# Load order, a half-size rope table and five all-ones products in an eight-core attention and expert kernel

## The chip, the cores and the metric

The kernel runs on one Trainium2 chip, on 8 cores, four on each of its two dies (cores 0 to 3 are die 0, cores 4 to 7 are die 1). No core talks to another. The metric is device time in microseconds (us) of one execution, which is that of the slowest core; lower is better.

## The reference

`x` is 4 batches of 256 tokens of width 128. A perceiver block attends from the normed tokens (the latents) to the context and to themselves, with a rotary embedding (rope) on the context's keys, and a mixture of 8 experts (top 2) follows.

```python
x = x + tanh(g_xattn) * attn(ctx_1024, layernorm(x))     # 8 heads of 64
    # xn = LN(ctx), ln = LN(latents);  q = ln @ Wq * 64**-0.5
    # k = concat(rope(xn @ Wk), ln @ Wk);  v = concat(xn @ Wv, ln @ Wv)
    # out = softmax(q @ k.T) @ v @ Wo
x = x + tanh(g_ffn) * moe(layernorm(x))
    # route = softmax(z @ Wr + br), top 2 of 8, renormed
    # sum_e route_e * (relu(z @ W1[e] + b1[e]) @ W2[e] + b2[e])
```

All tensors are float32.

## The kernel before

A core owns 128 of the 1024 output rows: half a batch. Each engine has its own instruction list, written by hand, and each step waits for semaphores that other engines or DMAs raise. Nothing is scheduled by a program.

**Loads.** SyncE issues all DMAs on one queue in this order (L249 to L260): context tokens, the batch's tokens, `small` (128 x 62: router weights, affine scales, gates, biases), `qk[0]`, `qk[1]` (key and query weights of head pairs 0 and 1, 128 x 256 each), the rope table (128 x 512: cosines and signed sines for 256 positions), `qk[2]`, `qk[3]`, the value and output weights, eight expert weights of 512 KB, and `b2`.

**Start.** TensorE (PE) runs 21 products of an all-ones bf16 tile `warm` (`keep_warm`, L346 to L350, 256 columns each) while the tokens land. VectorE (DVE) and ScalarE (ACT) norm them. PE transposes the normed tokens (L386, L390, with three more all-ones products between the two), and ACT (L539, which waits for `small`) and DVE (L691) bring them back as `keys_t`, with the affine scale of the norm.

**Projections.** For each head pair p, `project_context(p)` (L276) is one float32 product of 256 columns, as is `project_latents(p)` (L281); `project_queries(p)` (L286) is one of 128 columns, two for p = 0, one of them with weights turned by halves, which GpSimd (POOL) copies at L835. The trace shows a float32 product as two matmul records. PE's order is context 0, queries 0 and 1, context 1, latents 0 and 1, two transposes (L298), context 2, queries 2 and 3, context 3. DVE multiplies each context projection by the rope table (`rope_products`, L585, order 1, 0, 2, 3) once `kc_ok[p]` and `ld_rope` have come. POOL then turns the sine half by four copies of 32 x 256 and adds (`turn_keys`, L826), for pairs 1, 2, 3; pair 0 needs no turn, its scores use the turned queries instead.

**The rest.** Scores (L301), softmax (max on DVE, exp on ACT), transposes of the probabilities (L328), the weighing of the keys by three products each (`three`, L270), output projection (L344), a second norm, routing, and the experts (up L363, down L377), of which PE has 8 times 8 products.

PSUM has eight banks of 512 float32 columns. The key projections write the first 256 columns of their bank.

Of the kernel before, what the change touches and what calls it, by code (L numbers as in the profile page):

```python
# [11 lines left out]
P = 128  # L12
# [9 lines left out]
HEAD_DIM = 64  # L22
# [30 lines left out]
def flamingo_kernel(nc, dims, tokens_in, small_in, rope_in, qk_in, wvo_in, b2_in, w12_in, out):  # L53
# [10 lines left out]
    with ExitStack() as ctx:  # L64
# [105 lines left out]
        ld_ctx, ld_x, ld_small, ld_rope, ld_wvo, ld_b2 = (sem(f"ld_{n}") for n in ("ctx", "x", "small", "rope", "wvo", "b2"))  # L170
        ld_qk = [sem(f"ld_qk{p}") for p in range(NP)]
        ones_ok = sem("ones_ok")
        turned_ok = sem("turned_ok")
        shifted_ok = sem("shifted_ok")
        turn_added = sem("turn_added")
# [71 lines left out]
        @block.sync  # L247
        def _(sp):
            sp.dma_start(tokens[:, 0:QT, :], tokens_in[:, 0:QT, :]).then_inc(ld_ctx, 16)  # L249
            sp.dma_start(tokens[:, QT:KT, :], tokens_in[:, QT:KT, :]).then_inc(ld_x, 16)  # L250
            sp.dma_start(small[:], small_in).then_inc(ld_small, 16)
            sp.dma_start(qk[0][:, KEY:TURNED], qk_in[:, 0]).then_inc(ld_qk[0], 16)
            sp.dma_start(qk[1][:, KEY:TURNED], qk_in[:, 1]).then_inc(ld_qk[1], 16)
            sp.dma_start(rope[:], rope_in).then_inc(ld_rope, 16)
            for p in range(2, NP):
                sp.dma_start(qk[p][:, KEY:TURNED], qk_in[:, p]).then_inc(ld_qk[p], 16)
            sp.dma_start(wvo_raw[:], wvo_in).then_inc(ld_wvo, 16)
            for e in range(E):
                sp.dma_start(w12[:, e, :], w12_in[e]).then_inc(ld_w12[e], 16)
            sp.dma_start(b2[:], b2_in).then_inc(ld_b2, 16)  # L260

            sp.wait_ge(expert_added, E)
            sp.dma_start(out, y_acc[:]).then_inc(stored, 16)
            sp.wait_ge(stored, 16)

        @block.tensor
        def _(pe):
            T = nc.tensor

            def three(dst, lhs, rhs, start, stop):  # L270
# [2 lines left out]
                T.matmul(dst, lhs[0], rhs[1], start=False, stop=False)  # L273
                return T.matmul(dst, lhs[1], rhs[0], start=False, stop=stop)  # L274

            def project_context(p):  # L276
                pe.wait_ge(ld_qk[p], 16)
                pe.wait_ge(ctx_t_ok, QT)
                T.matmul(key_ctx_banks[p][:, 0:S], qk[p][:, KEY, :], keys_t[:, CONTEXT], start=True, stop=True).then_inc(kc_ok[p], 1)  # L279

            def project_latents(p):  # L281
                pe.wait_ge(ld_qk[p], 16)
                pe.wait_ge(lat_t_ok, QT)
                T.matmul(key_lat_banks[p][:, 0:S], qk[p][:, KEY, :], keys_t[:, LATENTS], start=True, stop=True).then_inc(kl_ok[p], 1)  # L284

            def project_queries(p):  # L286
# [295 lines left out]
        def _(dve):  # L582
            V = nc.vector

            def rope_products(p):  # L585
                dve.wait_ge(kc_ok[p], 1)
                dve.wait_ge(ld_rope, 16)
                projected = key_ctx_banks[p][:, 0:S].rearrange("p (a s) -> p a s", a=1).broadcast_to([P, 2, S])
                V.tensor_tensor(k_parts[:, p], projected, rope[:], ALU.mult).then_inc(rope_ok[p], 1)  # L589

# [223 lines left out]
        @block.gpsimd  # L814
        def _(pool):
            G = nc.gpsimd

            G.memset(warm[:], 1.0).then_inc(warm_ok, 1)  # L818
            G.memset(ones[:], 1.0).then_inc(ones_ok, 1)
            pool.wait_ge(ones_ok, 1)  # L820
            G.affine_select(ident, ones[:], pattern=[[-1, P]], compare_op=ALU.is_equal, fill=0.0, base=0,
                            channel_multiplier=1).then_inc(ident_ok, 1)
            def by_halves(w):
                return w.rearrange("p (h t c) -> p h t c", h=2, t=2)

            def turn_keys(p, n):  # L826
                pool.wait_ge(rope_ok[p], 1)
                for block in range(4):
                    own, other = (slice(b * HEAD_DIM // 2, (b + 1) * HEAD_DIM // 2) for b in (block, block ^ 1))
                    G.tensor_copy(k_shifted[own, p, :], k_parts[other, p, 1, :]).then_inc(shifted_ok, 1)  # L830
                pool.wait_ge(shifted_ok, 4 * n)
                G.tensor_tensor(k_all[:, p, CONTEXT], k_parts[:, p, 0, :], k_shifted[:, p, :], ALU.add).then_inc(turn_added, 1)

            pool.wait_ge(ld_qk[0], 16)
            G.tensor_copy(by_halves(qk[0][:, TURNED]), by_halves(qk[0][:, QUERY])[:, :, ::-1, :]).then_inc(turned_ok, 1)  # L835
            pool.wait_ge(turned_ok, 1)
            turn_keys(1, 1)
            pool.wait_ge(turn_added, 1)
            turn_keys(2, 2)
            pool.wait_ge(turn_added, 2)  # L840
            turn_keys(3, 3)


            bias = Steps(pool, bias_step)
            pool.wait_ge(ld_b2, 16)
            pool.wait_ge(r_w_ok, 1)
            bias(G.tensor_tensor(b2_parts[:], b2[:], r_w[:].rearrange("p (e o) -> p e o", o=1).broadcast_to([P, E, D]), ALU.mult))  # L847
            half = E // 2
            while half:
                bias.wait()  # L850
                bias(G.tensor_tensor(b2_parts[:, 0:half], b2_parts[:, 0:half], b2_parts[:, half:2 * half], ALU.add))
                half //= 2
            assert bias.n == BIAS_STEPS
# [47 lines left out]
```

## Time and profile before

| | us |
|---|---|
| median of 3 runs | 55.82 (55.67 to 56.18) |
| the profiled execution | 55.57 |
| its span on the slowest core (core 7) | 53.8 |
| its span on the core of the page (core 5) | 53.6 |
| median span of die 0, of die 1 | 48.8, 53.7 |

Busy on core 5, of 53.6 us: PE 49.8 (93%), weight loads 43.8 (82%, beside the products), DVE 32.0 (60%), ACT 27.7 (52%), POOL 12.4 (23%). A span runs from a core's first to its last instruction; the execution's time is some 1.8 us longer than the longest span. The granted clock is the share of the full TensorE clock (2.4 GHz) that the chip let through; matmul ends are modelled, so a busy PE can hide short waits.

### The profile page before, as it was taken

What the parts mean: (1) busy time and instruction counts of PE and PEld (TensorE: products, weight loads), DVE (VectorE), ACT (ScalarE), POOL (GpSimd) and SP (SyncE); (2) the same over time, 40 slices, a digit from 0 to 9 for tenths busy, and PEclk for the clock granted to TensorE, in tenths of its full rate; (3) what the DMA queues carried; (4) which work ended last, traced back from release to release, by engine and by line L of the source; (5) the groups of instructions that cost most, each with busy time, mean ns of one, the idle gap of its engine ahead of it and who ended that gap; (6) DMA issues with size and microseconds to landing.
All of it is one profiled execution on the core that took longest, in us unless ns stands there. A gap on an engine that the chain in (4) does not pass through costs nothing.

```text
span 53.6 us, 1025 instructions; the slowest of 8 cores (48.4 to 53.8 us)
## 1 busy us (share of the span) xinstructions
PE 49.8 (93%) x338; PEld 43.8 (82%) x338; DVE 32.0 (60%) x101; ACT 27.7 (52%) x80; POOL 12.4 (23%) x27
## 2 busy tenths in 40 slices
PE   2999899999999999999999999999999999999920
PEld 1766689977776449999999987999999999999900
DVE  0069546896985799778495088649988420213420
ACT  3713593720899458799823202005999825627000
POOL 4100200788888000000000000000000999300000
PEclk9999999998888888888888888888888888888887
DMA  0467958999999989984000000000000000000001
GB/s 0 138 146 140 272 123 226 269 281 315 312 373 330 339 281 398 269 321 183 28 0 0 0 12 0 0 0 0 0 0 0 0 0 0 0 0 0 0 0 49
DMA packets 2740, 6.44 MB, mean 120 GB/s; under 512 B 432, under 2 KB 1328, under 8 KB 2736
## 3 DMA queue, kind: packets, MB, share of 16 engines
q1 hardware_dynamic: 2736, 6.39, 39.6%
q8 instruction: 2, 0.03, 0.3%
q14 instruction: 2, 0.02, 0.1%
HBM read 6.32 MB, written 0.07 MB: 119 GB/s over the span
## 4 chain that ended last, share of the span: by engine, by line
PE 92%; ACT 1%; DVE 1%; issue 1%; POOL 0%; POOLq 0%
PE bank L363 17%; PE bank L377 16%; PE bank L349 10%; PE bank L328 8%; PE bank L308 6%; PE bank L344 4%; PE bank L274 4%; PE bank L284 4%; PE bank L273 4%; PE bank L272 4%; PE bank L279 3%; PE bank L292 2%; PE bank L322 2%; ACT keys_t L539 1%; PE bank L298 1%; PE bank L312 1%
## 5 line engine op out<-in xcount | busy, mean ns | idle before, releaser
L377 PE MATMUL bank<-w,hidden 128*128 128x128 f32 x64 | 9.4, 308 | 0.0
L377 PEld LDWEIGHTS bank<-w,hidden 128*128 128x128 f32 x64 | 9.0, 223 | 0.0
L508 ACT ACTIVATE probs<-bank,neg_max 128x512 f32<-128x512 f32 x8 | 5.4, 684 | 3.9 <-DVE neg_max L593 3.9
L847 POOL TENSOR_TENSOR b_parts<-b,r_w 128x1024 f32<-128x1024 f32 x1 | 1.9, 1896 | 24.0 <-DVE r_w L798 24.0
L527 ACT ACTIVATE hidden<-bank,small 128x128 f32<-128x128 f32 x20 | 5.7, 364 | 3.1 <-PE bank L377 3.1
L349 PE MATMUL bank<-warm 128*128 128x256 bf16 x30 | 6.3, 380 | 1.1 <-POOL warm L818 1.1
L807 DVE SCALAR_TENSOR_TENSOR y_acc<-bank,r_w,y_acc 128x128 f32<-128x128 f32 x7 | 2.5, 351 | 7.0 <-PE bank L377 6.9
L363 PE MATMUL bank<-z_t,w 128*128 128x128 f32 x40 | 6.2, 308 | 0.0
L349 PEld LDWEIGHTS bank<-warm 128*128 128x128 bf16 x30 | 3.9, 132 | 2.4 <-POOL warm L818 1.1
L363 PEld LDWEIGHTS bank<-z_t,w 128*128 128x128 f32 x40 | 5.8, 223 | 0.0
L604 DVE TENSOR_TENSOR pt_lo<-bank,pt_hi 128x512 fp32r<-128x512 f32 x8 | 5.4, 686 | 0.6 <-ACT pt_hi L513 0.6
L830 POOL COPY k_shifted<-k_parts 32x256 f32<-32x256 f32 x12 | 4.7, 393 | 4.3 <-DVE k_parts L589 3.6
L593 DVE TENSOR_REDUCE neg_max<-bank 128x1 f32<-128x512 f32 x8 | 5.2, 684 | 0.8 <-PE bank L316 0.5
L527 ACT ACTIVATE hidden<-up_scaled,small 128x128 f32<-128x128 f32 x12 | 3.7, 387 | 3.6 <-DVE up_scaled L735 3.6
L272 PE MATMUL bank<-pt_hi,keys_hi 128*128 128x256 f32 x16 | 5.2, 328 | 0.0
L328 PEld LDWEIGHTS bank<-ident,probs 128*128 128x128 f32 x32 | 4.2, 156 | 1.1 <-issue 0.9
L513 ACT ACTIVATE pt_hi<-bank 128x512 fp32r<-128x512 f32 x8 | 4.8, 598 | 0.5 <-PE bank L328 0.4
L328 PE MATMUL bank<-ident,probs 128*128 128x128 f32 x32 | 4.9, 307 | 0.0
L274 PE MATMUL bank<-pt_hi,keys_lo 128*128 128x256 f32 x16 | 4.9, 305 | 0.0
L273 PE MATMUL bank<-pt_lo,keys_hi 128*128 128x256 f32 x16 | 4.9, 304 | 0.0
L363 PE MATMUL bank<-centred_t,w 128*128 128x128 f32 x24 | 3.8, 316 | 0.0
L308 PE MATMUL bank<-k_all,queries 64*128 64x512 f32 x12 | 3.6, 715 | 0.0
(111 smaller groups left out, 82.2 us busy)
## 6 DMA issues: line engine op xcount, KB each, us to landing
w<-in_w SPq DMA_DIRECT2D x8, 512.0 KB, 12.5
qk<-in_qk SPq DMA_DIRECT2D x4, 128.0 KB, 4.3
wvo_raw<-in_wvo SPq DMA_DIRECT2D x1, 512.0 KB, 7.1
b<-in_b SPq DMA_DIRECT2D x1, 512.0 KB, 15.9
tokens<-in_tokens SPq DMA_DIRECT2D x2, 128.0 KB, 2.3
rope<-in_rope SPq DMA_DIRECT2D x1, 256.0 KB, 3.6
out_x<-y_acc SPq DMA_DIRECT2D x1, 64.0 KB, 1.6
small<-in_small SPq DMA_DIRECT2D x1, 31.0 KB, 3.5
```

The source lines that it names most:

```text
L272: T.matmul(dst, lhs[0], rhs[0], start=start, stop=False)
L273: T.matmul(dst, lhs[0], rhs[1], start=False, stop=False)
L274: return T.matmul(dst, lhs[1], rhs[0], start=False, stop=stop)
L308: T.matmul(sims[:], queries[rows(c), p + 1, :], k_all[rows(c), p, :], start=True, stop=True).then_inc(sim_ok[p], 1)
L328: last = T.transpose(turn_banks[h][:, tile(kt)], probs[:, h, tile(kt)], ident)
L349: T.matmul(dst[:, tile(0, 2)].rearrange("p (t q) -> p t q", q=P), warm[:], warm[:].rearrange("p (t q) -> p t q", t=1).broadcast_to([P, 2, ...
L363: last = T.matmul(up_banks[e % len(up_banks)][:, tile(t)], w12[:, e, tile(t)], (centred_t if e < EARLY else z_t)[:], start=True, stop=True)
L377: last = T.matmul(down_banks[e % len(down_banks)][:, 0:D], hidden[:, e % HIDDEN, t, :], w12[:, e, H + t * D:H + (t + 1) * D], start=t == 0 ...
L508: A.activation(probs[:, h, :], score_banks[h][:], ACT.Exp, bias=neg_max[:, h:h + 1], accum_out=sums[:, h:h + 1]).then_inc(exp_ok[h], 1)
L527: A.activation(hidden[:, e % HIDDEN, t, :], up_scaled[:, e, t, :] if e < EARLY else up_banks[e % len(up_banks)][:, tile(t)], ACT.Relu, bia ...
L593: V.tensor_reduce(neg_max[:, h:h + 1], score_banks[h][:], AX.X, ALU.max, negate=True).then_inc(max_ok[h], 1)
L604: V.tensor_tensor(pt_lo[:, h // 2, :, h % 2, :], turn_banks[h][:].rearrange("p (k q) -> p k q", k=KT), pt_hi[:, h // 2, :, h % 2, :], ALU. ...
```

## The change

- SyncE loads `qk[0]` ahead of `small`.
- The rope table comes from memory with 64 partitions instead of 128 (its lower 64 rows equal its upper 64). POOL copies it to the other 64 partitions after `ld_rope`, behind its copy of the turned weights and ahead of `turn_keys(1)`. A semaphore `rope_spread` tells of it, and `rope_products` waits for it too.
- `spacer` is one all-ones bf16 product of 256 columns into the unused upper half of the bank that the next product writes. One stands ahead of each of context 1, latents 0, latents 1, context 2 and context 3. Nobody reads them.

```diff
--- before.py
+++ after.py
@@ -170,6 +170,7 @@
         ld_ctx, ld_x, ld_small, ld_rope, ld_wvo, ld_b2 = (sem(f"ld_{n}") for n in ("ctx", "x", "small", "rope", "wvo", "b2"))
         ld_qk = [sem(f"ld_qk{p}") for p in range(NP)]
         ones_ok = sem("ones_ok")
+        rope_spread = sem("rope_spread")
         turned_ok = sem("turned_ok")
         shifted_ok = sem("shifted_ok")
         turn_added = sem("turn_added")
@@ -248,10 +249,10 @@
         def _(sp):
             sp.dma_start(tokens[:, 0:QT, :], tokens_in[:, 0:QT, :]).then_inc(ld_ctx, 16)
             sp.dma_start(tokens[:, QT:KT, :], tokens_in[:, QT:KT, :]).then_inc(ld_x, 16)
+            sp.dma_start(qk[0][:, KEY:TURNED], qk_in[:, 0]).then_inc(ld_qk[0], 16)
             sp.dma_start(small[:], small_in).then_inc(ld_small, 16)
-            sp.dma_start(qk[0][:, KEY:TURNED], qk_in[:, 0]).then_inc(ld_qk[0], 16)
             sp.dma_start(qk[1][:, KEY:TURNED], qk_in[:, 1]).then_inc(ld_qk[1], 16)
-            sp.dma_start(rope[:], rope_in).then_inc(ld_rope, 16)
+            sp.dma_start(rope[0:HEAD_DIM], rope_in).then_inc(ld_rope, 16)
             for p in range(2, NP):
                 sp.dma_start(qk[p][:, KEY:TURNED], qk_in[:, p]).then_inc(ld_qk[p], 16)
             sp.dma_start(wvo_raw[:], wvo_in).then_inc(ld_wvo, 16)
@@ -273,14 +274,21 @@
                 T.matmul(dst, lhs[0], rhs[1], start=False, stop=False)
                 return T.matmul(dst, lhs[1], rhs[0], start=False, stop=stop)
 
+            def spacer(dst):
+                T.matmul(dst[:, S:2 * S], warm[:], warm[:].rearrange("p (t q) -> p t q", t=1).broadcast_to([P, 2, P]), start=True, stop=True)
+
             def project_context(p):
                 pe.wait_ge(ld_qk[p], 16)
                 pe.wait_ge(ctx_t_ok, QT)
+                if p:
+                    spacer(key_ctx_banks[p])
                 T.matmul(key_ctx_banks[p][:, 0:S], qk[p][:, KEY, :], keys_t[:, CONTEXT], start=True, stop=True).then_inc(kc_ok[p], 1)
 
             def project_latents(p):
                 pe.wait_ge(ld_qk[p], 16)
                 pe.wait_ge(lat_t_ok, QT)
+                if p < 2:
+                    spacer(key_lat_banks[p])
                 T.matmul(key_lat_banks[p][:, 0:S], qk[p][:, KEY, :], keys_t[:, LATENTS], start=True, stop=True).then_inc(kl_ok[p], 1)
 
             def project_queries(p):
@@ -585,6 +593,7 @@
             def rope_products(p):
                 dve.wait_ge(kc_ok[p], 1)
                 dve.wait_ge(ld_rope, 16)
+                dve.wait_ge(rope_spread, 1)
                 projected = key_ctx_banks[p][:, 0:S].rearrange("p (a s) -> p a s", a=1).broadcast_to([P, 2, S])
                 V.tensor_tensor(k_parts[:, p], projected, rope[:], ALU.mult).then_inc(rope_ok[p], 1)
 
@@ -834,6 +843,9 @@
             pool.wait_ge(ld_qk[0], 16)
             G.tensor_copy(by_halves(qk[0][:, TURNED]), by_halves(qk[0][:, QUERY])[:, :, ::-1, :]).then_inc(turned_ok, 1)
             pool.wait_ge(turned_ok, 1)
+            pool.wait_ge(ld_rope, 16)
+            G.tensor_copy(rope[HEAD_DIM:P], rope[0:HEAD_DIM]).then_inc(rope_spread, 1)
+            pool.wait_ge(rope_spread, 1)
             turn_keys(1, 1)
             pool.wait_ge(turn_added, 1)
             turn_keys(2, 2)
@@ -880,7 +892,7 @@
                                   across(_np.arange(E, 0, -1, dtype=_np.float32), E), across(g["g_xattn"], 1), across(g["g_ffn"], 1),
                                   g["gamma_x"][:, None], g["beta_x"][:, None], g["gamma_l"][:, None], g["beta_l"][:, None],
                                   g["b1"].reshape(-1, P).T], axis=1),
-        "rope": rope,
+        "rope": rope[:HEAD_DIM],
         "qk": _np.stack([Wk.reshape(D, -1, P), g["Wq"].reshape(D, -1, P)], axis=2),
         "wvo": _np.stack([by_rows(Wv.T), by_rows(g["Wo"])], axis=2),
         "b2": _np.broadcast_to(g["b2"], (P, E, D)),
```

On PE, from the first transposes of the keys to the first scores, the kernel before has (`keys_t` are the normed tokens, `bank` is PSUM; L279 is a context projection, L284 latents, L292 queries, L298 transposes, L312 the first scores):

```order
5 L298 MATMUL bank<-ident,keys_t 128x128 x2
6 L279 MATMUL bank<-keys_t,qk 128x256
7 L292 MATMUL bank<-keys_t,qk 128x128 x3
8 L279 MATMUL bank<-keys_t,qk 128x256
9 L284 MATMUL bank<-keys_t,qk 128x256 x2
10 L298 MATMUL bank<-ident,keys_t 128x128 x2
11 L279 MATMUL bank<-keys_t,qk 128x256
12 L292 MATMUL bank<-keys_t,qk 128x128 x2
13 L279 MATMUL bank<-keys_t,qk 128x256
14 L312 MATMUL bank<-k_all,queries 128x256 x2
```

The same place on PE after the change, where the lines are those of the changed file (L278 is the spacer, L285 a context projection, L292 latents, L300 queries, L306 transposes):

```order
7 L300 MATMUL bank<-keys_t,qk 128x128 x3
8 L278 MATMUL bank<-warm 128x256
9 L285 MATMUL bank<-keys_t,qk 128x256
10 L278 MATMUL bank<-warm 128x256
11 L292 MATMUL bank<-keys_t,qk 128x256
12 L278 MATMUL bank<-warm 128x256
13 L292 MATMUL bank<-keys_t,qk 128x256
14 L306 MATMUL bank<-ident,keys_t 128x128 x2
15 L278 MATMUL bank<-warm 128x256
16 L285 MATMUL bank<-keys_t,qk 128x256
17 L300 MATMUL bank<-keys_t,qk 128x128 x2
18 L278 MATMUL bank<-warm 128x256
19 L285 MATMUL bank<-keys_t,qk 128x256
```

Five single products were put in; the order of the others is as before. On POOL, between the copy of the turned weights (L835 before, L844 now) and the first turn of the keys, the changed kernel has one more copy, of 64 partitions by 512:

```order
9 L830 AFFINE_SELECT ident<-ones 128x128
10 L844 COPY qk<-qk 128x128
11 L847 COPY rope<-rope 64x512
12 L839 COPY k_shifted<-k_parts 32x256 x4
13 L841 TENSOR_TENSOR k_all<-k_parts,k_shifted 128x256
```

The turns of the keys stand behind it in POOL's list, as they were.

## Rows read from the trace of the kernel before

**Rows 1.** The page: span and busy time by engine, core 5.

```profile
span 53.6 us, 1025 instructions; the slowest of 8 cores (48.4 to 53.8 us)
...
PE 49.8 (93%) x338; PEld 43.8 (82%) x338; DVE 32.0 (60%) x101; ACT 27.7 (52%) x80; POOL 12.4 (23%) x27
```

**Rows 2.** Spans and granted clocks of cores and dies.

```profile
core 7: 53.8 us, clock 0.853
die 0 (median of its cores): 48.8 us, clock 1.000
die 1 (median of its cores): 53.7 us, clock 0.853
```

**Rows 3.** Windows, core 5: PE, PEld, DVE, ACT, POOL busy; clock; DMA share; GB/s.

```profile
9.50:11.75 2.25, 2.25 (x17) 1.82 (x17) 2.02 (x6) 1.32 (x4) 1.84 (x5) 1.00 0.99 269
11.75:12.25 0.50, 0.50 (x8) 0.45 (x6) 0.50 (x2) 0.00 (x0) 0.46 (x1) 0.86 0.83 320
12.25:20.00 7.75, 7.75 (x50) 4.89 (x47) 6.23 (x13) 5.09 (x13) 4.59 (x10) 0.81 1.00 325
```

**Rows 4.** The same view, core 0, from the second norm to the end.

```profile
32.00:46.50 14.50, 14.28 (x128) 14.09 (x127) 8.55 (x34) 9.10 (x33) 4.34 (x4) 1.00 0.00 0
```

**Rows 5.** The chain that ended last, core 5: start, length, what.

```profile
8.35 0.43 PE bank L279 x2
8.79 0.86 PE bank L284 x4
...
10.74 0.43 PE bank L279 x2
11.18 0.63 PE bank L312 x4
...
31.63 0.40 PE bank L349 x3
```

**Rows 6.** Timeline, core 5: start, length, instruction, idle before it and its releaser.

```profile
5.74 0.29 POOL L835 COPY qk<-qk 128x128 f32<-128x128 f32 x1 [4.22 <-DMA qk<-in_qk]
5.79 0.49 PE L349 MATMUL bank<-warm 128*128 128x256 bf16 x3
5.95 0.81 ACT L539 ACTIVATE keys_t<-bank,small 128x128 f32<-128x128 f32 x2 [1.10 <-PE bank L386]
...
6.12 0.38 PE L390 MATMUL bank<-ident,normed 128*128 128x128 f32 x2
...
8.82 1.29 DVE L589 TENSOR_TENSOR k_parts<-bank,rope 128x512 f32<-128x512 f32 x2
...
9.65 1.75 POOL L830 COPY k_shifted<-k_parts 32x256 f32<-32x256 f32 x4 [3.62 <-DVE k_parts L589]
```

**Rows 7.** Line L349, core 5: weight loads, ns min/median/max.

```profile
L349 PEld LDWEIGHTS bank<-warm x30: 98/147/147, 1.1 to 32.9; 128*128 128x128 bf16 x30
```

**Rows 8.** Tile `small`, core 5: issue, and time from issue to landing.

```profile
L251 SPq DMA_DIRECT2D small<-in_small x1: 422/422/422, 1.7 to 1.7; - x1
...
DMA to landing us min/median/max: 3.5/3.5/3.5
```

**Rows 9.** Tile `small`, core 1: what its readers sat idle for.

```profile
  DMA small<-in_small: 0.5, 1
```

**Rows 10.** Tile `rope`, core 5: issue, and time from issue to landing.

```profile
L254 SPq DMA_DIRECT2D rope<-in_rope x1: 429/429/429, 3.1 to 3.1; - x1
...
DMA to landing us min/median/max: 3.6/3.6/3.6
```

**Rows 11.** Tile `rope`, core 3: what its readers sat idle for.

```profile
  DMA rope<-in_rope: 0.3, 1
```

**Rows 12.** Groups by form, POOL, core 5: busy us, mean ns, idle before.

```profile
L830 POOL COPY k_shifted<-k_parts 32x256 f32<-32x256 f32 x12 | 4.7, 393 | 4.3 <-DVE k_parts L589 3.6
...
L851 POOL TENSOR_TENSOR b_parts<-b_parts 128x512 f32<-128x512 f32 x1 | 1.3, 1267 | 0.1
...
L835 POOL COPY qk<-qk 128x128 f32<-128x128 f32 x1 | 0.3, 289 | 4.2 <-DMA qk<-in_qk 4.2
```

## The prediction

> **What bounds the kernel now.** I read the page first. TensorE (PE) is busy for 49.8 of the 53.6 us of core 5, and VectorE, the next, for 32.0 [rows 1]. The view of the cores comes second, and it splits the chip in two: the cores of die 0 have a median span of 48.8 us at a granted clock of 1.000, those of die 1 53.7 us at 0.853, with core 7 the longest at 53.8 [rows 2]. The program is the same on all of them, so 4.9 us of the time hang on the clock of one die. The windows show where it falls: core 5 has 1.00 up to 11.75 us, 0.86 in the next half microsecond and 0.81 from then on, that is 0.81 of 2.4 GHz; PE had been busy without a gap in the window before, and the DMA share was 0.99 [rows 3]. On core 0 the clock is still 1.00 in the experts' stage, at 32 to 46.5 us, in which PE is busy for 14.28 of 14.50 us [rows 4]. So a full load of PE alone doesn't bring the clock down on that die.
>
> The chain of waits says what sets the end on die 1. In the stage of the change it runs through PE without a hole: context 1 at 8.35 for 0.43 us, latents 0 and 1 at 8.79 for 0.86, context 3 at 10.74 for 0.43, and the first scores at 11.18 [rows 5]. VectorE and GpSimd only follow there: the rope products begin at 8.82, and GpSimd's turning of the keys at 9.65, after 3.62 us of idle time that ended with a rope product [rows 6]. What is put into PE's list between 7 and 11 us is paid in full on die 1, and a DMA or a GpSimd step there is paid only when its slack is gone.
>
> **The five all-ones products.** None is in this place before, but the same product runs elsewhere. On core 5, three take 0.40 us on the chain at 31.63 [rows 5], 0.133 each at a clock of 0.81 [rows 3], so 0.108 at the full clock. At the full clock, three begin at 5.79 and the transposes behind them at 6.12 [rows 6]: 0.11 each. That price supposes that both weight loads are hidden, its own below the product ahead and that of the key projection below it. The weight load has a median of 0.147 us [rows 7]; were it wholly exposed each time, a spacer would cost 0.108 + 0.147 = 0.255. The bounds are thus 0.54 and 1.27 us for five, not below nothing, since they depend on no data and cover no wait in a stream that has no hole. I take 0.11 each, 0.55 us, the row of three in a row, because ahead of each spacer stands a product at least as long as its weight load.
>
> Is a part of it given back by slack further on? On die 1 I see none: the chain stays on PE. What it does to the clock is a second term. If the fall comes at the same moment as before, 0.55 us of work that ran ahead of it now runs behind it. The price of a microsecond at the lower clock is 4.9 us [rows 2] over the 42 us from 11.75 to 53.7, 0.117 us, and that makes 0.06. If the fall moves along with the work, it is nothing. I take 0.06.
>
> **Weights ahead of `small`.** On core 5 `small` lands 3.5 us after its issue at 1.7, so at 5.2 [rows 8]. Its reader, ScalarE's L539, begins at 5.95 and had waited for PE's transpose, while `qk[0]` was there at 5.74, when GpSimd began to copy it [rows 6]. The two loads change places, and before the change both had landed at 5.74. So I expect the later of them at about 5.74 again, 0.2 us ahead of its need: cost nothing, gain nothing. The cover is thin. If 128 KB in front put `small` back by more than 0.75 us, L539 is late, with the transposes to tokens and all projections behind it, one for one. On core 1 `small` already ended an idle time of 0.5 us [rows 9]; there the exchange may cost up to 0.5, but core 1 is on die 0, which has 4.9 us to spare as long as die 1 sets the time. `qk[0]` comes earlier, and nobody on the chain waits for it, so that brings nothing.
>
> **Half the rope table and GpSimd's copy.** On core 5 the table lands 3.6 us after its issue at 3.1, at 6.7 [rows 10]; half of it lands no later. No copy of 512 columns is in the trace. Those of GpSimd take 0.289 us for 128 columns and 0.393 for 256, so 0.104 more for 128 columns and some 0.60 for 512; the upper bound is a two-input operation of 512 columns, 1.267 [rows 12]. The table is whole at 7.3 to 8.0, and the first rope product begins at 8.82 [rows 6], or 8.93 behind one spacer: hidden by 0.9 to 1.6 us. GpSimd has nothing else to do in that time, since it idles until 9.65. Behind the waiting copy stand the turns of keys 1 to 3, which need a rope product anyhow. On core 3 the load was late, and the rope product waited for it for 0.3 us [rows 11]; there the load comes earlier and the copy takes that back, a matter of some tenths, again on die 0. The 128 KB that are no longer read let `qk[2]`, `qk[3]` and the expert weights come earlier, and on die 1 the chain has no wait for a DMA. So this edit is worth nothing on die 1.
>
> **The sum.** 55.57 (the profiled execution) + 0.55 + 0.06 + 0 + 0 = 56.18 us. The profiled execution lies 0.25 below the median of the runs, 55.82, so the median after should be 55.82 + 0.61 = 56.43, rounded 56.4. A measurement of this kernel can tell about 1% from no change, 0.56 us: the forecast stands on that line.
>
> **Rivals.** *First: die 1 keeps its clock.* On core 5 the fall comes 5.6 us after the start of the last transposes of normed tokens at 6.12 [rows 6], and PE's products between the two are all float32 and of live data. The spacers take a place of 0.55 us among them, so PE is on live data for some 10% less of that stretch. What speaks for it: die 0 runs the same program at 1.00 to the end [rows 2, 4], so the two dies lie on either side of a line, and the change is put where die 1 crosses it. Against it: the runs of before lie within 1.1% of this profiled execution (55.57 to 56.18), so the clock seems to fall each time, by some margin, and long dense stages are yet to come. Then the slowest core would be at 48.8 + 0.55 = 49.35, with 1.77 around the span and the 0.25 to the median 51.4 us: faster by 8%. It decides from the point at which the fall is put off for good.
>
> The Trainium skill (TensorE: Matmul & The Clock Gate, Part 1) has a rule for this: a peak-current limiter takes a whole die to 13/16 of the clock when its cores run dense products, depending on the data, and all-ones operands don't trip it. The trace agrees as to the level, 0.81 [rows 3], and as to the die: the median of die 1 is 0.853 over the span, that of die 0 1.000 [rows 2]. Whether five all-ones products among the projections are enough, no row shows. By that rule the sum could come out at this rival's time.
>
> *Second: the fall is only put off.* Each microsecond at the full clock gives back 0.117, so 4.7 us pay for the spacers. A fall at 16 to 30 us makes 55.9 to 54.3. That the scores after 12 us work on one head's 64 rows at a time speaks for some delay, the steady time of the runs against a long one.
>
> *Third: the spacers or `small` cost more.* With all weight loads exposed it is 55.82 + 1.27 + 0.15 = 57.2; with `small` late by 0.5 it is 56.4 + 0.5 = 56.9. The thin cover of 0.2 us speaks for it, and the smooth row of three products against it.
>
> *Fourth: the loads gain.* They would if a DMA stood in die 1's chain; none does, so I give it no share of its own.
>
> **How the numbers follow.** The forecast (clock falls as before, cheap spacers) gets 0.45, with a range of its own of 55.9 to 56.9; die 1 keeps its clock 0.30; the fall is put off 0.12; more expensive 0.13. Faster by over 1%: 0.30 and half of 0.12, 0.36. Slower by over 1%: 0.13 and somewhat over half of 0.45, 0.38. Within 1%: the rest, 0.26. The range must reach to the first rival, since the others hold only 0.70 together: 51.1 to 56.9. It leaves out the expensive end and the edges of the other cases.
>
> **What would show it.** Right: on core 5 the granted clock falls between 11.5 and 12.5 us again; five more matmuls in PE's list, each some 0.11 us between its neighbours on the chain; first scores at 11.7 instead of 11.18; L539 still waits for PE's transpose and not for `small`; the rope copy of 0.6 us ends before 8.2; rope products begin at 8.9. Wrong: a clock of 1.00 on both dies (first rival), a fall after 14 us (second), ScalarE's idle time before the keys ended by the load of `small`, or VectorE's by GpSimd's copy (third).

## The result, and the profile after

| | before | changed |
|---|---|---|
| median of 10 runs, us | 55.99 | 53.75 |
| lowest and highest, us | 55.47 to 58.25 | 50.60 to 56.46 |
| profiled execution, us | 55.57 | 50.85 |

The executions of the changed kernel fall into two groups, 50.6 to 51.9 us and 55.6 to 56.5 us, five of the ten timed runs in each. The kernel before has only the second. So the median of 53.75 stands between two heaps and describes no execution. Where no core lost its clock, the ratio to the kernel before is 0.906 (95% interval 0.896 to 0.916). An execution belongs to the one group or the other by whether some core's granted clock falls to 0.81. In half of the executions no core lost it, as the first rival had it; in the other half at least one pair of cores did, where the forecast had a whole die.

The page and the view of the cores of the changed kernel, where all eight keep 1.000:

```profile
span 49.1 us, 1037 instructions; the slowest of 8 cores (48.0 to 49.1 us)
...
PE 44.9 (91%) x343; PEld 39.1 (80%) x343; DVE 31.8 (65%) x101; ACT 27.3 (56%) x80; POOL 13.0 (26%) x28
```

```profile
core 3: 49.1 us, clock 1.000
...
core 5: 48.4 us, clock 1.000
...
die 0 (median of its cores): 48.6 us, clock 1.000
die 1 (median of its cores): 48.6 us, clock 1.000
```

Against [rows 2], the span of die 1 went from 53.7 to 48.6 us. Five matmuls were added (338 to 343) and PE's busy time fell from 49.8 us on core 5 [rows 1] to 44.9 on core 3, the core of this page, and 44.6 on core 5: the same work and five products more, at a higher clock. The windows of core 5, columns as in [rows 3]:

```profile
9.50:11.75 2.25, 2.25 (x16) 1.75 (x16) 1.69 (x4) 1.32 (x4) 1.82 (x5) 1.00 0.95 233
11.75:12.25 0.50, 0.50 (x6) 0.46 (x8) 0.50 (x3) 0.00 (x0) 0.48 (x1) 1.00 0.92 295
12.25:20.00 7.75, 7.75 (x62) 5.36 (x59) 7.13 (x14) 5.65 (x15) 4.59 (x10) 1.00 1.03 323
```

PE is as full as before in all three and the DMAs are as busy; only the clock's column differs, 1.00 in place of 0.86 and 0.81. In the last stretch 62 matmuls ran where 50 did. The chain of waits of core 5, start and length in us:

```profile
8.27 0.11 PE bank L278
8.38 0.43 PE bank L285 x2
8.81 0.11 PE bank L278
8.92 0.43 PE bank L292 x2
...
11.21 0.43 PE bank L285 x2
11.65 0.63 PE bank L320 x4
```

A spacer (L278) takes 0.11 us and stands on the chain in full; the first scores start at 11.65, against 11.18 in [rows 5]. GpSimd's copy of the table, by form, and the rope products in core 5's timeline:

```profile
L847 POOL COPY rope<-rope 64x512 f32<-64x512 f32 x1 | 0.6, 607 | 3.2 <-DMA rope<-in_rope 3.2
```

```profile
7.70 0.61 POOL L847 COPY rope<-rope 64x512 f32<-64x512 f32 x1 [3.20 <-DMA rope<-in_rope]
...
8.85 0.69 DVE L598 TENSOR_TENSOR k_parts<-bank,rope 128x512 f32<-128x512 f32 x1 [0.25 <-PE bank L285]
```

The copy ends at 8.31, 0.5 us ahead of its reader, which waited for PE and not for it. `small` is another matter. The tile view of core 3, readers' idle time and time to landing (issue at 2.2):

```profile
  DMA small<-in_small: 1.6, 1
...
DMA to landing us min/median/max: 4.4/4.4/4.4
```

There it landed at 6.6, behind its need, and core 3 is the slowest core of this execution. On core 7 it ended an idle time of 1.4 us.

What the five products cost at the full clock shows on core 2, which kept 1.00 in both profiled executions and began its first context projection at 7.17 before and 7.18 after. These starts are those of the timeline, up to 0.2 us ahead of the chain's. The first scores came 0.56 us later (11.20, then 11.76), but the experts' first product only 0.12 us later, before and after:

```profile
31.04 1.61 PE L363 MATMUL bank<-centred_t,w 128*128 128x128 f32 x12
```

```profile
31.16 1.60 PE L371 MATMUL bank<-centred_t,w 128*128 128x128 f32 x12
```

At the full clock the chain of the kernel before runs through GpSimd's three turns of the keys (lines of core 2: the rope product that starts them, the end of the third turn, and the scores that wait for it):

```profile
8.91 0.70 DVE k_parts L589
...
16.80 0.74 POOL k_all L832
17.54 0.14 issue
17.68 1.13 PE bank L308 x4
```

The turns start with the product of context 1, and only one spacer stands ahead of that. The chain of the changed kernel on core 2 stays on PE: the other four spacers fill time in which PE had slack. On die 1 before, at 0.81 from 12 us on, PE is the slower of the two, and the chain is PE's [rows 5].

### The profile page after: what moved, and what is told of

Its sections match the earlier page's. It is cut to its first block, busy times and chain, and to the rows that moved or that the text cites. A ratio compares the mean times of both kernels' runs of the same rounds, so it can differ in the third digit from the quotient of the medians.

```text
span 49.1 us, 1037 instructions; the slowest of 8 cores (48.0 to 49.1 us)
## 1 busy us (share of the span) xinstructions
PE 44.9 (91%) x343; PEld 39.1 (80%) x343; DVE 31.8 (65%) x101; ACT 27.3 (56%) x80; POOL 13.0 (26%) x28
## 4 chain that ended last, share of the span: by engine, by line
PE 80%; DMA 9%; SPq 2%; ACT 2%; issue 1%; DVE 1%
PE bank L371 15%; PE bank L385 15%; DMA small<-in_small 9%; PE bank L336 7%; PE bank L316 6%; PE bank L352 4%; PE bank L273 4%; PE bank L292 4%; PE bank L275 4%; PE bank L274 4%; PE bank L285 4%; PE bank L300 2%; PE bank L330 2%; ACT keys_t L547 2%; PE bank L306 1%; PE bank L357 1%
## 5 line engine op out<-in xcount | busy, mean ns | idle before, releaser
L385 PE MATMUL bank<-w,hidden 128*128 128x128 f32 x64 | 8.0, 275 | 0.0
L385 PEld LDWEIGHTS bank<-w,hidden 128*128 128x128 f32 x64 | 7.5, 192 | 0.0
L371 PE MATMUL bank<-z_t,w 128*128 128x128 f32 x40 | 5.3, 275 | 0.0
L371 PEld LDWEIGHTS bank<-z_t,w 128*128 128x128 f32 x40 | 4.9, 192 | 0.0
L336 PEld LDWEIGHTS bank<-ident,probs 128*128 128x128 f32 x32 | 3.6, 141 | 0.9 <-issue 0.8
L336 PE MATMUL bank<-ident,probs 128*128 128x128 f32 x32 | 4.2, 275 | 0.0
L371 PE MATMUL bank<-centred_t,w 128*128 128x128 f32 x24 | 3.2, 283 | 0.0
L525 ACT ACTIVATE u_t<-bank 128x128 f32<-128x128 f32 x8 | 1.9, 280 | 2.4 <-PE bank L275 2.3
## 6 DMA issues: line engine op xcount, KB each, us to landing
w<-in_w SPq DMA_DIRECT2D x8, 512.0 KB, 11.5
```

The source lines that it names most:

```text
L336: last = T.transpose(turn_banks[h][:, tile(kt)], probs[:, h, tile(kt)], ident)
L371: last = T.matmul(up_banks[e % len(up_banks)][:, tile(t)], w12[:, e, tile(t)], (centred_t if e < EARLY else z_t)[:], start=True, stop=True)
L385: last = T.matmul(down_banks[e % len(down_banks)][:, 0:D], hidden[:, e % HIDDEN, t, :], w12[:, e, H + t * D:H + (t + 1) * D], start=t == 0 ...
```

## Experiments

Theory A is that the all-ones products keep the clock because they interrupt the work on live data ahead of the point at which it falls. Rivals: the loads do it (B); only the place beside each live product counts (C); the later start of what follows does it (D). I count pairs of cores, since in every execution the cores 0 and 1, 2 and 3, 4 and 5, 6 and 7 fell or stayed together, and call a pair fallen when the lower mean clock of its two cores is under 0.9. The runs were made on five chips, A to E here, each with the kernel before beside them, and the chips differ a lot; only rows of one chip are compared. The pairs of one execution are not independent, so small differences of the counts prove nothing. The executions of the result above stand apart, as their chip is not on record: 7 of 48 pairs of the changed kernel fell there, in twelve executions.

| chip | kernel | median us | runs | fallen pairs |
|---|---|---|---|---|
| A | before | 56.03 | 17 | 54 of 68 |
| A | spacers_only | 56.10 | 6 | 5 of 24 |
| A | loads_only | 56.17 | 12 | 46 of 48 |
| A | live_spacers | 56.93 | 6 | 24 of 24 |
| A | ten_spacers | 52.14 | 6 | 1 of 24 |
| B | before | 55.49 | 11 | 14 of 44 |
| B | lumped | 51.12 | 6 | 0 of 24 |
| B | idle_gap | 51.37 | 6 | 0 of 24 |
| B | late_five | 56.81 | 8 | 19 of 32 |
| B | ten_single | 51.54 | 6 | 0 of 24 |
| C | before | 55.88 | 23 | 84 of 92 |
| C | changed_again | 56.48 | 13 | 49 of 52 |
| C | longer_start | 56.45 | 12 | 47 of 48 |
| C | short_gap | 55.65 | 11 | 24 of 44 |
| C | gap_old_loads | 55.86 | 8 | 12 of 32 |
| D | before | 55.74 | 7 | 23 of 28 |
| D | changed_third | 56.19 | 6 | 12 of 24 |
| D | gap_again | 51.39 | 4 | 0 of 16 |
| D | gap_and_four | 51.60 | 4 | 0 of 16 |
| D | two_gaps | 51.84 | 5 | 1 of 20 |
| E | before | 55.79 | 7 | 12 of 28 |
| E | lumped_old_loads | 51.12 | 4 | 0 of 16 |
| E | spread_old_loads | 50.74 | 4 | 0 of 16 |

One fallen pair makes the execution slow, so a kernel with 5 of 24 can still have a slow median (four of its six executions held at least one).

**Which of the edits (chip A).** The five products alone, on the kernel before:

```diff
+                if p:
+                    spacer(key_ctx_banks[p])
...
+                if p < 2:
+                    spacer(key_lat_banks[p])
```

> The kernel before plus the five all-ones products, loads as before. If the quiet products are what lets die 1 keep its clock (theory A), this does what the whole change did: a good part of its executions, about half, have a granted clock of 1.00 on all eight cores and take 50.6 to 51.6 us, the others about 56.2. If the load order and the half-size rope table are the cause (theory B), every execution has the fall on some core of die 1 near 12 us and takes 56.2 to 56.6, 0.55 us more than before for the five products.

The share of fallen pairs went from 54 of 68 to 5 of 24, and two executions had none, at 50.9 and 51.3 us; the others took 56.0 to 56.3. The reverse, the loads without the five:

```diff
-                if p:
-                    spacer(key_ctx_banks[p])
...
-                if p < 2:
-                    spacer(key_lat_banks[p])
```

> The changed kernel without the five products: qk[0] ahead of small, half the rope table and GpSimd's copy of it stay. Theory A: the clock falls as in the kernel before, in every execution or nearly, and the time is 55.6 to 56.2 us. Theory B: about half of the executions keep 1.00 everywhere and take 50.1 to 51.1 us.

Its ratio to the kernel before is 0.997 (0.992 to 1.003), and 46 of 48 pairs fell. Rival B is out. The loads seem even to favour the fall (46 of 48 against 54 of 68; below, late_five shows 19 of 32 against 14 of 44), but that is not settled by these counts.

What the loads do is to make `small` late. In the eleven profiled executions with the changed loads it landed 2.6 to 6.0 us after its issue and ended an idle time on 19 of 88 cores; in the nine with the old ones, 2.0 to 3.8 us and 1 of 72. The latest of loads_only is core 5, where PE then stood idle for 1.81 us ahead of its first projections:

```profile
  DMA small<-in_small: 3.7, 2
```

```profile
8.38 0.44 PE L299 MATMUL bank<-ident,keys_t 128*128 128x128 f32 x2 [1.81 <-ACT keys_t L540]
```

```profile
12.75:13.00 0.25, 0.25 (x2) 0.24 (x4) 0.25 (x1) 0.00 (x0) 0.21 (x1) 0.89 1.09 393
13.00:20.00 7.00, 7.00 (x48) 4.98 (x46) 5.64 (x12) 4.42 (x11) 5.31 (x11) 0.81 1.01 324
```

This speaks against rival D: the first context projection began at 8.65 us, against 7.09 on core 5 before, after an idle time longer than the gaps tried below, and the core fell all the same, at 12.8 us. An idle time ahead of the projections does not do what one among them does.

**What is in the products (chip A).** The strongest run: the same five products, type and shape, on live data.

```diff
-                T.matmul(dst[:, S:2 * S], warm[:], warm[:].rearrange("p (t q) -> p t q", t=1).broadcast_to([P, 2, P]), start=True, stop=True)
+                T.matmul(dst[:, S:2 * S], live[:], live[:].rearrange("p (t q) -> p t q", t=1).broadcast_to([P, 2, P]), start=True, stop=True)
...
+            G.tensor_copy(live[:], tokens[:, 0, :]).then_inc(live_ok, 1)
```

> The changed kernel, but its five products read a bf16 copy of the context tokens in place of the all-ones tile; type, shape and place are the same, and GpSimd makes the copy early, ahead of its copy of the weights. Theory A (all-ones data draw less, so that the die stays below its line): the fall is back in all or nearly all executions, 56 to 56.6 us. Rival A2 (a single-pass bf16 product among the float32 ones, or the mere later start of what follows, is enough, whatever it multiplies): as many executions keep their clock as in the changed kernel.

All 24 pairs fell, with a median of 56.93 us. Its cores, and the windows and chain of core 7:

```profile
core 7: 54.5 us, clock 0.853
die 0 (median of its cores): 54.3 us, clock 0.853
die 1 (median of its cores): 54.4 us, clock 0.853
```

```profile
9.50:11.75 2.25, 2.25 (x16) 1.84 (x14) 1.69 (x4) 1.32 (x4) 1.58 (x4) 1.00 0.97 264
11.75:12.25 0.50, 0.50 (x5) 0.36 (x6) 0.50 (x2) 0.00 (x0) 0.47 (x1) 0.81 1.05 336
```

```profile
8.54 0.11 PE bank L280
8.65 0.43 PE bank L287 x2
9.08 0.11 PE bank L280
9.19 0.43 PE bank L294 x2
```

The chain is that of the changed kernel, 0.11 and 0.43 in turn, and the clock falls all the same. So neither a bf16 product between the float32 ones nor the later start of what follows is enough, which is the best test of D. With the changed loads, this chip has no products (46 of 48), five on live data (24 of 24) and ten all-ones ones (1 of 24, below); the changed kernel with its five was not run on it, and spacers_only has the old loads. That the data decides is thus drawn from its neighbours and not from one strict pair. This is the rule that the forecast named from the Trainium skill (TensorE: Matmul & The Clock Gate, Part 1), that the limiter depends on the data and that all-ones operands don't trip it: by this run the trace agrees. In one point these runs differ from it: that page of the Trainium skill speaks of a whole die, while here single pairs fell, as in the execution of spacers_only with mean clocks of 0.86 and 0.85 on cores 4 and 5 and 1.00 on the six others.

**More of it (chips A and B).** Two products at each of the five places, in place of one:

```diff
-                    spacer(key_ctx_banks[p])
+                    for _ in range(2):
+                        spacer(key_ctx_banks[p])
```

> The changed kernel with two all-ones products at each of the five places. They cost another 5 x 0.11 = 0.55 us of TensorE. Theory A: a larger part of the executions keeps a clock of 1.00 than of the changed kernel (about half there), so most are at 51.2 to 52.2 us. If the five work by their place or by chance, the part stays at about half, with 51.5 us for those without a fall and 56.8 for those with it.

One pair of 24 fell. Three more pairs had a mean clock of 0.97, and this is a different thing. Core 2 of the profiled execution waited for `small`, which landed 6.0 us after its issue (tile view), and then ran at half the clock (windows, columns as in [rows 3]):

```profile
  DMA small<-in_small: 2.2, 2
...
DMA to landing us min/median/max: 6.0/6.0/6.0
```

```profile
5.00:8.50 3.50, 1.76 (x11) 0.90 (x9) 2.28 (x12) 0.62 (x2) 0.29 (x1) 1.00 0.97 233
8.50:12.00 3.50, 2.97 (x12) 2.67 (x13) 0.51 (x3) 2.34 (x5) 0.61 (x1) 0.51 1.00 267
```

PE was busy for 1.76 of 3.5 us, then was granted 0.51 of 2.4 GHz, the 1.2 GHz level, for 3.4 us; the core took 52.6 us against about 49. The late load doesn't always bring this: core 5 of loads_only, with PE busy for 1.40 us in the same stretch, kept 1.00 until 12.75. Ten single products, one ahead of every projection, on chip B:

```diff
+                spacer(query_banks[p])
                 for v, w in enumerate((TURNED, QUERY) if p == 0 else (QUERY,)):
```

> The changed kernel with one all-ones product ahead of every projection (four contexts, two latents, four times queries), ten in all, none two in a row. Theory A: fewer pairs fall than with five (12 of 72 so far), close to the 1 of 24 of two at each place, so nearly all executions are at 51.1 to 51.7 us and the median is below both kernels'. If the half clock that one core showed for 3.4 us with two at a place comes of the longer all-ones pieces, it is not seen here.

No pair fell; one core had a mean clock of 0.97 and took 53.4 us. Only the one half clock above was profiled, but the same mean of 0.97 on a single core, with a span some 3 us longer, stands in 10 pairs of the 372 with the changed loads, in six of their kernels, loads_only among them; the 444 pairs with the old loads have none (one pair stood at 0.95, on both cores). So it goes with the loads and doesn't need two products in a row.

**Form and place (chip B).** All five in one piece ahead of context 1:

```diff
+                if p == 1:
+                    for _ in range(5):
+                        spacer(key_ctx_banks[p])
```

> The changed kernel with all five all-ones products in one piece ahead of context 1, in place of one ahead of each of five projections. If what counts is how much of the stretch from 6 to 12 us is on live data (theory A), about as many pairs of cores lose their clock as with the five apart (7 of 48 and 5 of 24 so far), 50.6 to 51.6 us without a fall. If the single places matter (theory C: each live product of 256 columns needs a quiet one next to it), the later projections run as densely as before, and most pairs fall again, 56 us.

No pair fell, so C is out. Two executions had a mean clock of 0.97 on one core and took 53.7 and 53.8 us. This run also gives the price of one piece: this chip had two executions of the kernel before without any fall, at 50.2 and 50.4 us, and against those the lumped kernel's are slower, ratio 1.014 (1.006 to 1.021), 0.7 us. All five stand ahead of context 1 here, and so ahead of GpSimd's turns. From the first context product to the experts' first, by the timeline, a core at the full clock took 23.87 us before (core 2), 24.42 in the lumped kernel (core 1) and 23.98 in the changed one (core 2): 0.55 us for one piece and 0.11 for five apart. The same amount of time with nothing on PE:

```diff
+            pe.wait_ge(gap_ok, 1)
             project_context(1)
...
+            pool.wait_ge(q_mm[1], 1)
+            G.memset(gap[:], 0.0).then_inc(gap_ok, 1)
```

> The changed kernel without the five products; between queries 1 and context 1 TensorE waits instead for a GpSimd memset of 384 columns, an idle time of 0.5 to 0.7 us with nothing running on it. If quiet is what counts, idle is as quiet as all-ones: few pairs fall, as in the lumped kernel, 50.7 to 51.7 us. If an idle gap does not help, or makes the step into live data harder, most pairs fall: 56 to 56.8 us.

No pair fell and all six executions took 51.2 to 52.3 us; the ratio to the undisturbed ones of before is 1.020 (1.016 to 1.025), 1.0 us. Idle time works as well as all-ones on this chip. And the five products behind the first scores:

```diff
+            keep_warm(5, vo_banks[1])
             value_output_products()
```

> The changed kernel with the five all-ones products not among the projections but behind the scores of pairs 0 and 1, ahead of the value-output products, at about 13 us, behind the point at which the clock of before falls (11.6 to 11.9). Theory A says that they come too late: nearly all pairs fall as without them (47 of 48), 56.2 to 56.9 us. If the quiet products act on the kernel as a whole, as few pairs fall as in the changed kernel.

19 of 32 pairs fell, at least as many as before on this chip (14 of 44) and fewer than the nearly all that I expected from chip A, and the median was 56.81 us. The quiet must come ahead of the fall. In its profiled execution core 5 lost the clock at 11.0 us, before PE reached them:

```profile
10.75:11.25 0.50, 0.50 (x4) 0.22 (x4) 0.50 (x2) 0.18 (x2) 0.44 (x2) 0.90 0.54 156
11.25:20.00 8.75, 8.75 (x57) 5.66 (x55) 6.09 (x13) 4.62 (x11) 5.39 (x12) 0.81 0.99 327
```

**The hardest chip (C).** The changed kernel itself:

> The changed kernel itself, for the comparison on this chip. Theory A: pairs fall in a minority of cases, between the kernel before and the one with the idle gap; executions without a fall take 50.6 to 51.1 us.

This expectation failed. The cores of its profiled execution:

```profile
die 0 (median of its cores): 54.3 us, clock 0.853
die 1 (median of its cores): 54.0 us, clock 0.854
```

49 of 52 pairs fell, no execution was free of it, and the kernel was slower than before, 56.48 us against 55.88, ratio 1.010 (1.006 to 1.013). Here the forecast holds to the tenth: it had 0.61 us more, and 0.60 were measured; the cores that fell took 54.2 us on average, against 53.6 of those that fell before. Quiet work at the start, 24 all-ones products in place of 21:

```diff
-WARM_LOADS, WARM_KEYS, WARM_NORM, WARM_TURNED = 21, 3, 3, 3
+WARM_LOADS, WARM_KEYS, WARM_NORM, WARM_TURNED = 24, 3, 3, 3
```

> The kernel with the changed loads and without spacers or gap, but 24 all-ones products at the start in place of 21: 0.66 us more of quiet work ahead of the projections and none among them. Theory A: it does not help, pairs fall at least as often as in the kernel before of the same chip, and the time is 56.3 to 57 us. If a later start of the projections is what counts (rival D: the shift, not the quiet), few pairs fall.

47 of 48 fell. By itself this says little against D, since the five products don't help on this chip either and in its profile the first context product began at 7.82 us on two cores and at 6.63 to 7.53 on the others, against 6.29 to 7.42 before; core 5 of loads_only and live_spacers, on chip A, say it more clearly, and with them D is out. The idle gap on the kernel before, without the changed loads:

```diff
+            pool.wait_ge(q_mm[1], 1)
+            G.memset(gap[:], 0.0).then_inc(gap_ok, 1)
```

> The kernel before with its own loads, no spacer, and the idle gap alone: TensorE waits between queries 1 and context 1 for a GpSimd memset of 384 columns (0.6 us). If the gap alone makes the clock stay, no pair falls, or one or two, and the executions take 50.9 to 51.3 us. If it needs the changed loads too, pairs fall as often as in the kernel before of the same chip.

12 of 32 pairs fell, all on cores 0 to 3, and one execution of eight had none, which lies between the two outcomes that I had expected. The gap works with the old loads, but not well enough for this chip. Five products with the old loads, and the gap with the changed ones, were not run here, so what part of 49 against 12 belongs to the loads is open. A shorter one, a memset of 64 columns (idle for 0.33 us against 0.60):

```diff
-        gap = sb("gap", [P, 384])
+        gap = sb("gap", [P, 64])
```

> The same with a memset of 64 columns, so an idle time of some 0.35 us in place of 0.6. Theory A (the amount of quiet time counts): pairs fall more often than with 0.6 us and less often than in the kernel before; without a fall 50.6 to 50.9 us. If a short break is enough, none falls and this is the fastest version so far by median.

The timelines of PE, of gap_old_loads on core 0 and of short_gap on core 1, show the two lengths at context 1:

```profile
9.13 0.70 PE L281 MATMUL bank<-keys_t,qk 128*128 128x256 f32 x2 [0.60 <-POOL gap L841]
```

```profile
8.87 0.70 PE L281 MATMUL bank<-keys_t,qk 128*128 128x256 f32 x2 [0.33 <-POOL gap L841]
```

24 of 44 fell, at least one in each of the eleven executions. Either gap leaves far fewer falls than the 84 of 92 before. That the longer one is the stronger (12 of 32, one execution of eight without a fall) is not shown by so few. And the falls that are left come later, as the windows of core 1 show, the other three fallen cores of that execution with it; the mean clocks of the fallen cores, 0.86 to 0.87 in nearly all executions with either gap against 0.85 in nearly all of the kernel before, say the same:

```profile
12.25:15.25 3.00, 3.00 (x33) 2.30 (x30) 2.67 (x6) 0.99 (x3) 2.68 (x6) 1.00 1.01 300
15.25:16.00 0.75, 0.75 (x5) 0.65 (x6) 0.75 (x3) 0.75 (x3) 0.67 (x2) 0.91 1.21 388
16.00:20.00 4.00, 4.00 (x20) 2.09 (x19) 3.32 (x9) 3.11 (x8) 1.91 (x4) 0.81 0.96 327
```

That is the second rival, a fall that is only put off, and its price can be read: a fall at about 15.6 instead of 11.5 to 12.3 (the cores of changed_again) gave a median of 55.65 in place of 55.88 us, with the gap's own cost in it.

**Gap against products on one chip (D).** Both beside each other:

> The kernel before with the one idle gap of 0.6 us, for the comparison on the same chip. Theory A with a line that differs from chip to chip: fewer pairs of cores fall than in the changed kernel on the same chip. If the gap is no stronger than the five products, about as many.

> The changed kernel again. On two chips it kept the clock on most pairs or lost it on nearly all. If the chip decides (theory A), the share of pairs of the kernel before that fall on this chip foretells it: few with a share under 0.85 before, nearly all with one over 0.9. Times: 50.6 to 51.1 us without a fall, 56.3 to 56.6 with one.

The gap had no fall in 16 pairs, ratio to before 0.921 (0.909 to 0.934); the changed kernel had 12 in 24, at least one in each execution, 55.8 to 56.4 us. The rule that I had given, few falls below a share of 0.85 before, missed: before stood at 23 of 28, a share of 0.82, and half fell. A single share of the kernel before does not foretell the outcome. Gap and four products, then a second gap ahead of the first scores:

```diff
+                if p > 1:
+                    spacer(key_ctx_banks[p])
...
+                if p < 2:
+                    spacer(key_lat_banks[p])
```

> The kernel before with the idle gap ahead of context 1 and one all-ones product ahead of each of latents 0 and 1 and contexts 2 and 3. Theory A (quiet adds up): fewer pairs fall than with the gap alone on the same chip; without a fall 51.3 to 51.8 us. If the gap's break is all that counts, as many as with the gap alone.

```diff
+            pe.wait_ge(gap2_ok, 1)
             scores(0)
...
+            A.activation(gap2[:], rope[:].rearrange("p a s -> p (a s)"), ACT.Copy).then_inc(gap2_ok, 1)
```

> The kernel before with the idle gap ahead of context 1 and a second one ahead of the first scores, where TensorE waits for a copy of 512 columns on ScalarE, 0.4 to 0.8 us. With short gaps the fall came at 15.5 us in place of 12, so a second gap should take those late ones too: no falls or nearly none, all executions at 51.4 to 52.2 us. If the late falls don't hang on the quiet ahead of them, as many as with one gap.

With none left by one gap, neither could show that more is better; they only cost, 0.2 and 0.45 us in the median, so what they were expected to add went untested. One execution of two_gaps took 58.21 us with cores 2 and 3 at 0.84; I can't explain it.

**One piece or five (chip E).**

```diff
+                if p == 1:
+                    for _ in range(5):
+                        spacer(key_ctx_banks[p])
```

> The kernel before, its own loads, with all five all-ones products in one piece ahead of context 1. If a break of 0.55 us in one piece is what counts, whatever fills it, it does what the idle gap did on two chips (0 of 16 and 12 of 32 pairs fell) and clearly fewer pairs fall than with the five apart. If idle is quieter than all-ones, it does as the five apart. Without a fall 50.9 to 51.3 us.

> The kernel before, its own loads, with one all-ones product ahead of each of context 1, latents 0, latents 1, context 2 and context 3, for the comparison on the same chip: between the kernel before and the version with the five in one piece if the piece matters, equal to that version if it does not. Without a fall 50.6 to 51.3 us, with one 56.2.

Neither had a fall in 16 pairs, with 12 of 28 before, so this chip can't tell them apart by their falls; in price it can, 51.12 us for the piece and 50.74 for five apart, as the turns of the keys say. Why the gap beats the five products on chip D stays open: its form, its filling, its 0.60 us against 0.55, or its old loads. What the runs do give is the best version on a mild chip, and a second test of the five without the loads: the five products with the old loads, 50.4 to 51.05 us, a median of 50.74 against 55.79.

## Why the prediction was wrong

It forecast 56.4 us, and 0.38 for slower against 0.36 for faster. The measured median is 53.75, the other way, and it is faster by 9% where the clock stays. Where the median fell was in part the luck of the chip: five of ten executions held a fall, and on chips C and D the changed kernel's medians were 56.48 and 56.19. Step by step:

- *What bounds the kernel*: right for die 1. The 4.9 us hung on the clock of one die, and gaining that clock gave them back (53.7 to 48.6 us of span).
- *The five products*: right in size, 0.11 us each on the chain, first scores at 11.65 for the forecast's 11.7. With the fall in place the whole sum was right on chip C, +0.60 measured for +0.61. The first rival took the same 0.55 over to the full clock, and there it was wrong: on core 2 it cost 0.12, since the chain of a core at full clock ran through GpSimd, which the forecast read on die 1 only. So 51.4 was somewhat too high; the executions without a fall have a median of 51.1.
- *What the spacers do to the clock*: **the step that failed**. I set this term to 0.06 us by supposing that the fall comes at the same moment or moves with the work, and gave that 0.45 and a kept clock 0.30. The rival had its mechanism, place, price (51.4 us; measured 50.6 to 51.9) and a rule that spoke for it. I put it second because the runs of before were all alike, and read this as a wide margin. What the runs showed in place of the 0.06 us is a gain of 4.9 us: in the executions in which no pair fell, with a median of 51.1 against 55.99. A time that is always the same shows only that at least one pair falls each time. On chip B 14 of 44 pairs fell, and 9 of 11 executions held at least one: a small chance for each pair makes a large one for the slowest core. The view of the cores held the hint, one die at 1.000 and one at 0.853 in one execution of one program [rows 2].
- *Weights ahead of `small`*: partly wrong. On core 5 it held: `small` came in time. On core 3 it landed at 6.6 and ended an idle time of 1.6 us, and in the profile of ten_spacers it took 6.0 us to land and cost its core the full clock for 3.4 us. The step had core 1's 0.5 us as the most that the exchange may cost, and the third rival priced 0.5 too; ScalarE waited for it for up to 2.4 us (loads_only, core 5), and the half clock was in neither.
- *Half the rope table and the copy*: right in price, 0.607 us for the forecast's 0.60, and no one waited for it. "Half of it lands no later" was wrong: it landed at 7.6 on core 5 and not by 6.7, so the copy ended at 8.31, past the forecast's 8.2.
- *The four rivals*: the first was half of the truth; the second was seen on chip C with the short gap, another edit than this one; the third's late `small` was seen; the fourth stayed empty, as loads_only shows (ratio 0.997).

## What to carry to other kernels

When cores of one program show different granted clocks in one execution, the kernel may stand near a line, and a short quiet stretch, all-ones or idle, among TensorE's live products and ahead of the fall can be worth many times its cost; look for the moment of the fall, put the quiet ahead of it, and as little of it as possible ahead of the product that another engine's chain waits for. Judge such an edit by how many cores fall on several chips, not by a median, and expect it to be a plain loss of its own length where the fall stays. Put a small load that TensorE's first work needs ahead of large ones: behind one more of 128 KB it came too late on 19 of 88 cores instead of 1 of 72.

## What was not expected of the hardware

- The fall to 0.81 takes pairs of cores, not whole dies: in an execution of the kernel before on chip A, cores 2, 3 stood at 1.00 and cores 0, 1 at 0.85 (55.68 us).
- Chips differ: the same kernel before lost 14 of 44 pairs on one and 84 of 92 on another.
- An idle time of 0.60 us on TensorE, in the middle of the projections, left the 40 us behind it at the full clock in all 16 pairs on chip D, where 23 of 28 fell without it. Later stages, with PE as busy, did not bring the clock down.
- The same five instructions on live data instead of all-ones went with 24 of 24 fallen pairs (live_spacers) instead of 5 of 24 (spacers_only) on one chip, though with the changed loads in place of the old ones.
- A late load of 31 KB cost one core half of its clock for 3.4 us (ten_spacers, core 2), and another with as long a lull none (loads_only, core 5).
